# Softmax blocks of an attention layer: transposed by a DMA in place of TensorE

### What does this kernel compute?

```python
xn = _layernorm(x)                                   # x: (4, 2048, 2048)
q, k, v = split(xn @ w_atten.T)                      # 16 heads of 128, q and k turned by rope
att = softmax(causal(q @ k.T / sqrt(128)))
s = (att @ v) @ w_proj.T
h = silu(xn @ w_gate.T) * (xn @ w_up.T)              # 8192 wide
g = silu(sparsify_2to4(h) @ w_down.T)                # the two largest |h| of each four are kept
out = x + s * g
```

### What does the change do?

Each block's `pbf` is read by one transposing DMA on the SyncE queue, which writes straight to `pT`. TensorE's transposes and both copies out of PSUM are gone, with `second_batches`. `pbf` keeps its one buffer, so the multiply that fills it waits for the DMA of the block before. The swaps of the rope (two DMAs of 64 KB each) are issued on the same queue, now between the transposing ones in the order of the windows.

```diff
+        def turn_p(w):            # SyncE
+            e.wait_ge(S["v_nr"], w + 1)
+            if w // 2:
+                e.wait_ge(S["p_pv"], w // 2)
+            n = 2 * (w % NB + 1)
+            e.dma_start_transpose(out=pTv[:, 0:n, (w % 2) * 128:(w % 2 + 1) * 128],
+                                  in_=pbf[:, 0:128 * n]).then_inc(S[f"dT{w % 2}"], 16)
...
-        while r < len(ROPE_NO):
+        while r < 12:
             swap(r)
             r += 1
+        for w in range(NW + 1):
+            if w:
+                turn_p(w - 1)
+            for u in LEAVE_EARLY[w] + LEAVE_LATE[w]:
+                if u in ROPE_NO:
+                    swap(ROPE_NO[u])
...
         def values(pair):         # TensorE
-            e.wait_ge(S["v_te"], 2 * pair + 2)
-            if second_batches(2 * pair + 1):
-                e.wait_ge(S["a_te"], second_batches(2 * pair + 1))
+            e.wait_ge(S["dT0"], 16 * (pair + 1))
+            e.wait_ge(S["dT1"], 16 * (pair + 1))
...
             steps(parts[0])
-            if w:
-                turn_p(w - 1)
             steps(parts[1])
...
                 if w >= 2:        # VectorE, ahead of the multiply into pbf
-                    e.wait_ge(S["p_t"], w - 1)
-                    if (w - 2) % NB >= 4:
-                        e.wait_ge(S["p_t1"], second_batches(w - 2))
+                    e.wait_ge(S[f"dT{w % 2}"], 16 * (w // 2))
                 e.tensor_scalar_mul(pbf[:, 0:ncol], pexp[:, 0:ncol], rc[b][:, 0:1]).then_inc(S["v_nr"])
...
-                leave_p(w - 1)    # VectorE; ScalarE's own leave_p goes too
```

More of the change, by code:

```diff
@@ L59 @@
     "p_u", "a_u", "dSW0", "dSW1", "v_t1", "v_t2", "v_ro",
-    "p_s", "v_mx", "v_nm", "a_ex", "v_rc", "v_nr", "p_t", "p_t1", "v_te", "a_te", "p_pv", "a_y",
+    "p_s", "v_mx", "v_nm", "a_ex", "v_rc", "v_nr", "dT0", "dT1", "p_pv", "a_y",
     "p_pj", "a_se", "dS0", "dS1", "dS2", "dS3",
@@ L106 @@
 STEPS = [17, 18, 19, 20, 20, 21, 22, 23]
-def second_batches(w):
-    return 4 * ((w + 1) // NB) + max(0, (w + 1) % NB - 4)
 def cut(first, last):
@@ L412, in turn_x @@
                 mm.then_inc(S["p_xt"])
-        def turn_p(w):
-            n = 2 * (w % NB + 1)
-            e.wait_ge(S["v_nr"], w + 1)
-            if w:
[L419 to L429, removed]
         def values(pair):
             h, jj = pair // 4, pair % 4
-            e.wait_ge(S["v_te"], 2 * pair + 2)
-            if second_batches(2 * pair + 1):
-                e.wait_ge(S["a_te"], second_batches(2 * pair + 1))
+            e.wait_ge(S["dT0"], 16 * (pair + 1))
+            e.wait_ge(S["dT1"], 16 * (pair + 1))
             if pair:
@@ L556, in leave @@
                 e.copy(raw[r % 2][:], ps[4 + u % 2][:]).then_inc(S["a_u"])
[L558 to L564, removed]
         def leave_y(pair):
@@ L604, in prog_scalar @@
                              accum_out=den[w % 2][:]).then_inc(S["a_ex"])
-            if w and (w - 1) % NB >= 4:
-                leave_p(w - 1)
             for u in LEAVE_LATE[w]:
@@ L659, in rope @@
                             t2[:].rearrange("p (j x) -> p j x", x=128), ALU.add).then_inc(S["v_ro"])
[L661 to L667, removed]
         e.memset(eps_c[:, 0:1], LN_EPS).then_inc(S["v_const"])
```

### What did one profiled run look like?

How to read it: one execution, slowest core, us unless ns; L and a number is a source line. 1 busy time by engine, 2 the same in 40 slices (tenths; PEclk the granted TensorE clock), 3 DMA queues, 4 the chain that set the end, 5 groups by cost and what they waited for, 6 DMA issues and landing times.

```text
span 2469.8 us, 35629 instructions; the slowest of 8 cores (2456.9 to 2469.8 us)
## 1 busy us (share of the span) xinstructions
PE 2282.1 (92%) x12736; PEld 1202.7 (49%) x12736; DVE 1008.8 (41%) x1441; ACT 612.4 (25%) x1058; POOL 137.4 (6%) x262
## 2 busy tenths in 40 slices
PE   3779999999999965999999999999999999999997
PEld 2447576574765733444444444444444444344443
DVE  4646767667676665003333333444333320110101
ACT  2233334333343333112222222222222200000000
POOL 0000000000000000000000000000000000000000
PEclk9899999999999986999999999999999999999999
DMA  9331322222222130563434343444544487656552
GB/s 225 117 82 36 60 44 44 52 44 51 45 44 50 30 72 1 129 144 72 82 70 85 69 86 69 85 95 90 107 96 92 94 199 147 158 102 142 118 116 77
DMA packets 82731, 217.37 MB, mean 88 GB/s; under 512 B 9984, under 2 KB 30592, under 8 KB 80000
## 3 DMA queue, kind: packets, MB, share of 16 engines
q0 software_dynamic: 37152, 135.28, 31.8%
q1 hardware_dynamic: 45408, 79.81, 10.1%
HBM read 312.57 MB, written 25.17 MB: 137 GB/s over the span
## 4 chain that ended last, share of the span: by engine, by line
PE 79%; DMA 8%; DVE 6%; issue 4%; ACT 2%; SPq 1%; DVEq 0%; ACTq 0%
PE ps L511 36%; PE ps L532 16%; PE ps L386 8%; PE ps L397 8%; DMA arena<-arena 5%; PE ps L496 5%; PE ps L477 2%; DVE arena L713 2%; PE ps L444 2%; DVE arena L648 1%; DMA arena<-xN 1%; PE ps L421 1%; DMA arena<-d_s 1%; DMA out<-arena 1%; ACT arena L603 1%
## 5 line engine op out<-in xcount | busy, mean ns | idle before, releaser
L511 PE MATMUL ps<-arena 128*128 128x512 bf16 x4096 | 884.2, 379 | 0.0
L511 PEld LDWEIGHTS ps<-arena 128*128 128x128 bf16 x4096 | 400.8, 98 | 483.3
L532 PE MATMUL ps<-arena 128*128 128x512 bf16 x2048 | 452.6, 384 | 17.5 <-ACT arena L633 16.5
L397 PE MATMUL ps<-arena 128*128 128x512 bf16 x1536 | 369.1, 393 | 6.5 <-ACT arena L586 6.5
L758 DVE TENSOR_TENSOR arena<-arena,ps 128x512 f32<-128x512 f32 x128 | 87.8, 686 | 675.9 <-PE ps L511 675.9
L532 PEld LDWEIGHTS ps<-arena 128*128 128x128 bf16 x2048 | 201.7, 99 | 268.4 <-issue 33.5
L386 PE MATMUL ps<-arena 128*128 128x256 bf16 x2048 | 238.8, 274 | 1.3 <-ACT arena L556 1.0
L397 PEld LDWEIGHTS ps<-arena 128*128 128x128 bf16 x1536 | 151.3, 101 | 174.7 <-issue 31.0
L603 ACT ACTIVATE arena<-ps,arena 128x256 f32<-128x256 f32 (+7 forms) x128 | 156.4, 1222 | 287.6 <-DVE arena L717 287.6
L713 DVE TENSOR_REDUCE arena<-ps 128x1 f32<-128x256 f32 (+7 forms) x128 | 173.5, 1356 | 105.2 <-PE ps L479 105.0
L386 PEld LDWEIGHTS ps<-arena 128*128 128x128 bf16 x2048 | 199.0, 98 | 27.6 <-issue 3.0
(11 more groups left out here) (48 smaller groups left out, 1356.8 us busy)
## 6 DMA issues: line engine op xcount, KB each, us to landing
arena<-wgu POOLq DMA_DIRECT2D x128, 512.0 KB, 6.3
arena<-wd POOLq DMA_DIRECT2D x64, 512.0 KB, 5.5
arena<-wqkv POOLq DMA_DIRECT2D x48, 512.0 KB, 5.6
arena<-xN SPq DMA_DIRECT2D x16, 1024.0 KB, 14.0
arena<-arena SPq DMA_DIRECT2D x192, 64.0 KB, 2.3
arena<-wp POOLq DMA_DIRECT2D x16, 512.0 KB, 6.0
d_s<-arena SPq DMA_DIRECT2D x32, 256.0 KB, 4.1
d_hT<-arena SPq DMA_DIRECT2D x16, 512.0 KB, 6.5
```

The lines of the kernel that those rows point to most:

```text
L397: mm = e.matmul(bank[:], w[:, f, :], xnv[tile // 2][:, f, (tile % 2) * 512:(tile % 2 + 1) * 512], start=(f == 0), stop=(f == NF - 1))
L511: mm = e.matmul(ps[2 * p + up][:], w[:, f, :], xnv[0][:, f, half * 512:(half + 1) * 512], start=(f == 0), stop=(f == NF - 1))
L532: mm = e.matmul(ps[bank][:], w[:, j, i * 128:(i + 1) * 128], hT[4 * q + j][:, half * 512:(half + 1) * 512], start=(q == 0 and j == 0), sto ...
```

### How fast was the old version?

| what | value |
|---|---|
| time | 2470.57 us (2470.1 to 2471.04, 2 runs) |
| the profiled execution | 2471.37 us; span of its slowest core 2469.8 us |
| TensorE (PE) matmul busy over the span | 2282.1 us, 92% |
| VectorE (DVE) / ScalarE (ACT) busy | 1008.8 us / 612.4 us |
| 300 to 900 us, most of the windows: PE busy, granted clock | 282.76 + 282.04 us, 0.98 |
| 935 to 1000 us, the last windows: PE busy, granted clock | 41.90 us of 65, 0.67 |
| DMA busy, 200 to 935 us | 0.24 of the 16 engines, 47 GB/s |

### What was expected?

The serial loop through the normalised block's one buffer was to bound it, mean 7.3 us a block: 0.85 x 112 + 3 x 16 = 145 us lost. Forecast 2585 us, between 2390 and 2780.

### What happened to the run time?

The kernel now needs 1.7% more time.

The changed kernel takes 2518.44 us (median of 11 runs, 2507.91 to 2851.31), the kernel before 2471.16 us on the same chip: 1.0166 times as long, 95% interval 1.0142 to 1.019. The profiled execution took 2508.93 us, its slowest core 2507.3 us. In some executions of either kernel the cores of one die show a lower granted clock and the time is longer by some per cent; ratios and traces here are of executions and cores without that.

What follows compares the result with a forecast made beforehand.

Steps and rivals of the forecast that it cites:

- the side: Whole kernel: forecast slower, chance 0.58 for slower, 0.25 for faster by over 2%, 0.17 for within 2%.
- the transfer's price: Transposing DMA of a 64 to 512 KB block: 1.7 us plus, in rows of 256 bytes, 0.9 us for each 64 KB.
- loop through one buffer: Multiply, issue and transfer through the normalised block's single buffer: 3.3 us smallest, 8.5 us largest block at plain transfer prices.
- TensorE's windows: TensorE's own time per block, which the loop must fit: estimated at 4.3 to 6.7 us.
- the case to which it gave 0.25: Transposing transfer lands in about 4 us for 512 KB, loop hides behind TensorE, about 2375 us; chance 0.25.
- surcharge for rows of 256 bytes: Transposing in 256-byte rows expected dearer than plain: 0.9 us for 64 KB instead of 0.6, loop mean 7.3 us.
- The relief of TensorE: Transposes and the wait ahead of them leave TensorE: 101 us over 92 blocks, 1.1 us a block.
- the 120 that were counted as the most: Upper limit of the gain over the 112 blocks with projection steps: at most about 120 us.
- the 48 us of the sum: Loss over the 16 blocks of the last heads, where nothing fills TensorE's waits: 3 x 16 us.

### Why was the prediction wrong: the side by luck, the size by the transfer's price?

**The main cause.** The kernel got slower because its transposing transfers are in flight together with the weight loads and land late beside them. In the measured pair the windows (from the first scores to the output projection) grew from 819 to 854 us. With the projection's weight loads cut to a thirty-second in both kernels they took 788 us before and, changed, 785 (two buffers for the normalised block) to 797 us (one buffer): of the 35 us at most 9 are left. In the changed trace 28 of 128 transfers landed late, by some 110 us together, one after 12.0 us where its size needs about 3.4; with small loads the lateness was 21 to 33 us. About half of the 35 us came through the single buffer, which VectorE may not refill before a late landing: with a second one alone the windows took 836 us. How much came through the transposing transfers themselves, and how much through the swaps of the rope that share their queue (VectorE's waits for them grew from 37 to 46 us), was not taken apart, nor where on their way loads and transfers get into each other's way.

**The side was luck.** The prediction had no term for other transfers in flight. Its loop through one buffer, with the measured 2.3 to 4.4 us for a transfer, takes 3.4 to 6.4 us by its own sum, less than the 4.3 to 6.7 us it gave TensorE's windows. It would have hidden, and the prediction's own working leads to about 2375 us, the case to which it gave 0.25. "Slower" came out through something else. The measured ratio of 1.0166 lies within 2%, the outcome to which it gave the least, 0.17.

**The price of the transfer: wrong.** The prediction took 1.7 us and 0.9 us for each 64 KB, from plain transfers and a surcharge for rows of 256 bytes. Measured were 2.3 us for 64 KB and 4.4 us for 512 KB, about 2.0 us and 0.3 us for each 64 KB, and a plain copy to the same places took 4.3 us for 512 KB. The row used as the plain price, 6.5 us for 512 KB, was that of a store to HBM, not of a copy within SBUF. The Trainium skill (Advanced Engine Details and Errata, "X-Bar Transpose (TRN2)") says that transposing DMAs are as fast as regular ones, and this trace nearly agrees: 4.4 against 4.3 us for 512 KB, 2.3 against 2.0 for 64 KB. This term made the forecast of 2585 us, 114 over the time before, where the ratio gives 41.

**The loop through one buffer as the bound: wrong for most blocks.** With 4.4 us the loop of the largest block takes 1.28 + 0.7 + 4.4 = 6.4 us, no longer than TensorE's window. It binds where a landing is late: a second buffer alone won 18 us of the windows' 854, and with small loads 10 us on one of two cores and none on the other.

**The relief of TensorE: too large.** The prediction counted 70 us of transposing in 92 blocks, 0.76 us a block, by adding the busy times of the two lines. Those records overlap with the matmuls behind them: in the windows of the kernel before (one core) the transposes' records cover 94 us, but only 62 us, 0.48 a block, in which no other matmul is busy. TensorE's busy time fell by 52 us (median), 0.40 a block; with the loads cut, from 721 to 665 us, 0.44 a block. Most of the rest went to the clock (below).

**What was missed beside the loads.** With small loads and two buffers the first 112 windows took 684 us for 701 before: with most late landings gone the change does win there, but 17 us (4 and 16 with one buffer, on two cores), not the 120 that were counted as the most. The values' matmul, which the prediction left out of its sum, waits for the landing of a head's last block, since the window behind it is the short first one of the next head: 35 us over the heads in that run. The last 16 windows, with no projection steps to fill TensorE, got longer as forecast, but by 13 us (from their first multiply to the output projection, 87 to 100 us with full loads, 87 to 101 with small ones), not by the 48 us of the sum. TensorE's waits for exponentials there are 55 us for 27 before (one core), and some 10 us go to the wait for the very last block. The loss there is 12 to 14 us in every run of the changed kernel, with small loads, a plain copy or a second buffer, though the second buffer was not in use there. What makes them was not tested; the transposing DMA also waits until TensorE has read `pT` for the pair before (SyncE stood 52 us for that in the windows), and no run gave `pT` a second buffer.

**The clock took part.** On core 1 the granted clock of the windows fell from 0.94 to 0.90. In the traces of the pair TensorE is granted one of two levels, 1.2 or 2.4 GHz, and its busy time at the lower one rose from a median of 63 to 87 us; at half the speed an estimated 12 us of that are lost. Right after one of the long waits, of 6.58 us, twelve of the values' matmuls took 2.54 us; twelve of the same form took 1.37 us in the kernel before.

### What carries over to other kernels?

A transfer that enters a loop of dependent steps must be priced beside the other traffic of the DMA engines, not by its median alone: look at the spread of its landings, and at which loads are in flight at those times. Busy times of groups of matmuls that follow each other closely can overlap, as 94 us of records did with 32 us of their neighbours here; what a removed group is worth is read from the engine's union over the stage. The second buffer helped mainly where late landings made the wait for the buffer the last one: 18 us with the loads, 0 to 10 without.

### What did the runs show of the hardware?

A transposing DMA within SBUF took nearly what a plain copy in the same pieces took, 4.4 and 4.3 us for 512 KB; what differs is the issue on SyncE, a median of 1.3 us against 0.6.

In the worst stretch, transfers in flight together took nearly as long as one after another would. A weight load, for which the kernel before has a median of 5.6 us, and a 320 KB block that needs about 3.4 us were both unfinished after 11 us, with two swaps between them that take 2.3 us each at the median before. In the packets of that stretch, worked out from the trace, the block's 256-byte packets took up to 1467 ns each, where they take 18 ns at the median. The Trainium skill (DMA: Bandwidth & Descriptors, "Issuing engines are not separate DMA queues") says that DMAs from the scalar, sync and gpsimd engines run on the same 16 DMA engines and interleave. The trace agrees in that separate queues did not keep SyncE's transfers and GpSimd's loads apart: 12.0 and 11.5 us for 3.4 and 5.6. It does not happen each time: 33 transfers had a load in flight and were not over 1 us late.

The weight loads, which have no row of their own in the chain that ended last in the kernel before, cost it about 1.7%: without most of them its windows fell from 819 to 788 us. The wait that shrank with them is VectorE's for the 64 KB swaps, from 37 to 8 us on one core.
